# Layer norm folded into the first weights, and the first projection spread over two stages, in a graph and mixture-of-experts kernel

## The chip, the cores and the metric

The kernel runs on one core of a Trainium2 chip. The metric is the device time of one execution in microseconds (us). The engines are TensorE (PE, with its weight loads PEld), VectorE (DVE), ScalarE (ACT), GpSimd (POOL) and SyncE (SP), which mostly issues transfers. Each runs its own list of instructions in order, and they wait for each other on semaphores.

## What is computed

Rows x are 6250 x 256, in 49 tiles of 128 rows. Two graph convolutions over 200,000 edges and a decoder give one residual, a mixture of eight experts beside a shared one gives a second. The part that the change touches is the start of the first convolution:

```
xn = (x - mean(x)) / sqrt(var(x) + 1e-5)                # row by row
deg = segment_sum(ew, dst); dis = rsqrt(deg) where deg > 0
h = xn @ W1                                             # 256 -> 64
out = segment_sum(dis[src] * ew * dis[dst] * h[src], dst) + b1
h = relu(out); z = relu(gcn_conv(h, W2, b2))
x = x + sigmoid(relu(z @ Wd1 + bd1) @ Wd2 + bd2)
x = x + shared_expert(norm(x)) + routed_experts(norm(x))
```

The sums over edges are matrix products: for each tile of 128 destination rows the kernel builds a dense adjacency tile of 128 x 6272 from one-hot encodings of the edges' ends, and multiplies it with the table g1 = dis * h.

## The kernel before

The program is a row of stages, with a barrier of all engines between two.

**Stage 1** (lines 190 to 538) sorts the edges into windows. SP loads the edge arrays, DVE and ACT build records of 12 bytes (`R`), SP stores them to memory and then loads x (`x_first` for tiles 0 to 41, `x_last` for the rest). DVE builds sample one-hots (line 399), PE adds them to a histogram (499), DVE makes the start of each of 25 windows of it (420), and POOL fetches the windows with 25 indirect transfers (320). Windows are then worked off in seven batches: DVE `own` (455), row moments of some tiles of x (444, 447), ACT `split` (332 to 341), DVE `rest` (464), PE turns the six fields (528), ACT and DVE copy them (354, 472). A last chain on DVE makes `rstd` and `nmr` (480 to 482), and with them the row scale and shift of the layer norm.

**Stage 2** (lines 610 to 935) begins with a phase of its own, called the early phase here. A group `gg` of keys is built by DVE in three instructions (`build`, 679 to 683), PE makes two units of sums of it (32 matmuls, line 819, 16 per unit), and ACT evicts each unit (772). There are four groups per tile. The first eight groups (`EARLY`) belong to tiles 0 and 1, and between them the projection of the x rows is put in: 25 pairs of row tiles, three pairs or four behind each group. For a pair, ACT normalises two tiles (`normalise`, 753), PE transposes them (`turn_x`, 828, four instructions), DVE copies the result from PSUM (`copy_x`, 690), PE multiplies it with `gw1` (`project`, 837, four matmuls, shown as eight passes), and ACT scales the 128 x 64 results by `dis` into g1 (`keep`, 761). After the first group DVE finishes the degrees (`mdeg`, 707 to 712) and PE turns `dis` (878), on which the first `keep` and the wide copy `disW` rest.

From tile t = 2 on, the **steady loop** takes a tile at a time: four groups of sums of tile t, and between them the product of tile t - 2 with g1 in three parts (`multiply`, 851), with a fold (`add_halves`, 862, 864) and the next layer's product (869) of tile t - 3. At t = 3 stands the handling of edges that no window covered (`Missed`, named m1): SP loads edge records (563), DVE makes indices and a one-hot (577 to 584), POOL gathers rows of the g1 table from memory (569), PE multiplies them (606), and DVE adds them (721, 726). At least one pass of this always runs. The gather needs the g1 table stored (line 928), and that store needs all 25 pairs kept. SP stores finished adjacency tiles (`tile_out`, 918).

## Time and profile before

| | us |
|---|---|
| median of 3 runs (2187.74 to 2192.66) | 2190.05 |
| profiled execution | 2191.47 |
| its span | 2189.7 |
| first unit of sums starts | 100.02 |
| first unit of the steady loop starts | 180.18 |
| a steady tile | 13.61 |

Times inside the span count from its start. A timeline row gives the start, the duration of what was merged into the row, the engine, the line, what was written from what, and in brackets the idle time ahead of it and what ended it. Durations of a merged row overlap the next row a little, so the distance between two starts is the better price of a repeated step.

### The profile page before, as it was taken

To read this page: it belongs to the slowest core of one execution; us is meant where nothing else is said; L and a number is where in the kernel's file an instruction comes from. 1 tells how busy PE (TensorE), PEld (TensorE's weight loads), DVE (VectorE), ACT (ScalarE), POOL (GpSimd) and SP (SyncE) were. 2 spreads that over 40 slices of the span, in tenths; PEclk is the share of its full clock that TensorE was granted. 3 is DMA by queue.
4 is the path that set the end of the run, shared out by engine and by line. 5 is a ranking of instruction groups with operands and counts; after the bars stand their busy time and mean duration, and the time that the engine had idled before them with its cause. 6 is when DMAs were issued, how large, how long until landed. Compare 5 with 4: busy or idle time off the path is not lost. (4 is left out here: it accounts for less than half of the span.)

```text
span 2189.7 us, 59507 instructions
## 1 busy us (share of the span) xinstructions
PE 1950.5 (89%) x25363; PEld 1862.2 (85%) x25363; DVE 1359.9 (62%) x2715; ACT 1027.5 (47%) x1938; POOL 361.9 (17%) x322
## 2 busy tenths in 40 slices
PE   1487999999999995599999999986999999999994
PEld 1376999999999995499999999986999999999994
DVE  6856999999999992244444444444444445454442
ACT  2664555555555551243433434334554555555552
POOL 4100000000000000011212212125222332232221
PEclk9998999999999998799999999978999999999997
DMA  8134555555555557999898888514223332332225
GB/s 266 38 119 149 237 237 237 237 237 237 237 237 237 237 244 248 375 399 359 339 336 324 332 323 336 214 39 114 43 43 85 79 83 47 78 82 44 43 46 139
DMA packets 108554, 423.58 MB, mean 193 GB/s; under 512 B 23497, under 2 KB 80345, under 8 KB 89309
## 3 DMA queue, kind: packets, MB, share of 16 engines
q1 hardware_dynamic: 80797, 372.01, 44.1%
q0 software_dynamic: 26432, 47.57, 10.0%
q8 instruction: 166, 2.72, 0.5%
q10 hardware_dynamic: 1120, 0.97, 0.2%
q14 instruction: 39, 0.32, 0.0%
HBM read 222.52 MB, written 204.38 MB: 195 GB/s over the span
## 5 line engine op out<-in xcount | busy, mean ns | idle before, releaser
L772 ACT ACTIVATE adj<-psum,evict_scale 128x784 f32<-128x784 f32 x392 | 338.0, 912 | 323.5 <-PE psum L819 323.0
L819 PE MATMUL psum<-key_weight,eq_low 128*128 128x98 f16 x6272 | 344.8, 213 | 20.5 <-DVE key_weight L683 20.4
L819 PEld LDWEIGHTS psum<-key_weight,eq_low 128*128 128x128 f16 x6272 | 317.6, 99 | 49.7 <-issue 24.3
L683 DVE TENSOR_TENSOR key_weight<-eq_high,weights 128x3136 f16<-128x3136 f16 x196 | 350.1, 1786 | 0.0
L971 PE MATMUL psum<-w_parts,h_parts_routed 128*128 128x256 f32 x2544 | 325.3, 289 | 15.6 <-DVE h_parts_routed L989 15.6
L971 PEld LDWEIGHTS psum<-w_parts,h_parts_routed 128*128 128x128 f32 x2544 | 315.6, 196 | 17.0 <-DVE h_parts_routed L989 17.0
L960 PE MATMUL psum<-x_parts_routed,w_parts 128*128 128x256 f32 x2544 | 316.3, 285 | 2.7 <-DVE x_parts_routed L1616 2.7
L851 PE MATMUL psum<-adj,g 128*64 128x128 f32 x4802 | 314.4, 277 | 0.0
L960 PEld LDWEIGHTS psum<-x_parts_routed,w_parts 128*128 128x128 f32 x2544 | 311.2, 193 | 3.3 <-DVE x_parts_routed L1616 3.3
L851 PEld LDWEIGHTS psum<-adj,g 128*64 128x64 f32 x4802 | 279.2, 138 | 6.2
L989 DVE TENSOR_TENSOR h_parts_routed<-gelu_out_routed,h_parts_routed 128x512 fp32r<-128x512 f32 x212 | 146.3, 693 | 217.9 <-ACT h_parts_routed L983 217.8
L1524 POOL DMA_INDIRECT result_sums<-ysb,marks_of_rows x106 | 174.0, 1641 | 444.6 <-ACT ysb L1599 418.9
L680 DVE TENSOR_TENSOR eq_low<-iota,src_low 128x2048 f16<-128x2048 f16 x196 | 239.0, 1219 | 0.0
L1599 ACT ACTIVATE ysb<-y_biased,row_weights 128x256 f32<-128x256 f32 x106 | 48.2, 502 | 295.7 <-DVE y_biased L1642 295.7
L979 ACT ACTIVATE gelu_out_routed<-psum,b1t 128x256 f32<-128x256 f32 x424 | 173.9, 460 | 7.5 <-PE psum L960 7.4
L1144 PE MATMUL psum<-adj,g 128*32 128x128 f32 x4802 | 154.5, 278 | 17.0 <-DMA adj<-adjacency 17.0
L960 PE MATMUL psum<-x_parts_shared,w1s_parts 128*128 128x256 f32 (+1 forms) x1200 | 157.9, 293 | 0.8 <-ACT gelu_out_shared L979 0.8
L1144 PEld LDWEIGHTS psum<-adj,g 128*32 128x32 f32 x4802 | 139.5, 111 | 20.1 <-DMA adj<-adjacency 18.4
L960 PEld LDWEIGHTS psum<-x_parts_shared,w1s_parts 128*128 128x128 f32 x1200 | 153.3, 198 | 1.0 <-ACT gelu_out_shared L979 1.0
L971 PE MATMUL psum<-w2s_parts,h_parts_shared 128*128 128x256 f32 x1176 | 148.0, 286 | 0.0
L989 DVE TENSOR_TENSOR h_parts_shared<-gelu_out_shared,h_parts_shared 128x512 fp32r<-128x512 f32 (+1 forms) x100 | 68.2, 682 | 124.6 <-ACT h_parts_shared L983 124.6
L971 PEld LDWEIGHTS psum<-w2s_parts,h_parts_shared 128*128 128x128 f32 x1176 | 143.6, 193 | 0.0
(282 smaller groups left out, 1907.5 us busy)
## 6 DMA issues: line engine op xcount, KB each, us to landing
adjacency<-adj SPq DMA_DIRECT2D x49, 3136.0 KB, 10.7
adj<-adjacency SPq DMA_DIRECT2D x49, 1600.0 KB, 10.2
adj<-adjacency SPq DMA_DIRECT2D x49, 1536.0 KB, 7.2
xin<-expert_rows SPq DMA_DIRECT2D x54, 260.0 KB
x<-in_x_dram SPq DMA_DIRECT2D x24, 256.0 KB, 10.5
result_sums<-x SPq DMA_DIRECT2D x24, 256.0 KB, 3.1
raw_up<-in_L_ffn_W1p_dram POOLq DMA_DIRECT2D x6, 1024.0 KB, 5.5
raw_down<-in_L_ffn_W2p_dram POOLq DMA_DIRECT2D x6, 1024.0 KB, 8.5
```

Of the source, the lines that this page charges most:

```text
L680: v.tensor_tensor(eqlo[b][:, :, :, :], iota2[:, :, :].unsqueeze(1).broadcast_to([P, g8, P, 2]), key(klo, P), ALU.is_equal)
L683: v.tensor_tensor(KW[b][:, :, :, :, :], eqhi[b][:, :, :, :].unsqueeze(1).broadcast_to([P, 4, g8, NB, 2]), w, ALU.mult).then_inc(s_key, 1)
L772: act.activation(o, sums_of.rearrange("p b (k h) -> p h b k", h=NB), ACT.Copy, scale=evs[:, :]).then_inc(s_ev, 1)
L819: last = pe.matmul(o, eqlo[b][:, q, :, r], KW[b][:, 2 * w:2 * w + 2, q, :, r], start=(w == 0), stop=(w == 1))
L851: last = pe.matmul(bank[6][h * H:(h + 1) * H, 0:P], g1[:, hb, :], A[t % 3][:, hb, :], start=(hb < 2), stop=True, skip_group_check=True)
L960: last = pe.matmul(o[:, (f % KQ) * UT:(f % KQ) * UT + W], w1[:, wp, k, f * P:(f + 1) * P], self.x[:, xp, k, 0:W], start=(n == 1), stop=(n ...
L971: last = pe.matmul(self.y[h][:, 0:D], self.h[:, hp, f, h * P:(h + 1) * P], w2[:, wp, f, :], start=(f == 0 and n == 0), stop=(f == KF - 1 a ...
L979: last = act.activation(self.g[:, f, 0:W], self.up_bank(u, q)[:, (f % KQ) * UT:(f % KQ) * UT + W], ACT.Gelu, bias=b1t[:, e * KF + f:e * KF ...
L989: v.tensor_tensor(self.h[:, LOWER, f, 0:W], self.g[:, f, 0:W], self.h[:, UPPER, f, 0:W].bitcast(f32), ALU.subtract).then_inc(self.s_hr, 1)
L1144: last = pe.matmul(o[L * (hb % 4):L * (hb % 4) + L, :], g2[:, hb, :], A[t % 2][:, hb, :], start=(hb < 4), stop=True, skip_group_check=True)
L1524: pool.indirect_dma_start(out=acc_dram, out_offset=bass.IndirectOffsetOnAxis(ap=meta[:, h, 0:1].bitcast(u32), axis=0), in_=ysb[:, h, :], i ...
L1599: last = act.activation(ysb[:, h, :], ysum[:, h, :], ACT.Copy, scale=wcur[:, h:h + 1])
```

## The change

The layer norm is linear in x but for the row scale: subtracting a row's mean and multiplying with W1 is the same as multiplying x with W1 from which each column's mean was taken. So the new kernel centres `gw1` once (PE sums its columns, DVE subtracts), multiplies raw rows, and puts `rstd * dis` (now in `nmr`) on the 64 results. `normalise` is gone. Twelve of the 25 pairs (`PRE`) are multiplied in stage 1, their results kept raw in g1, and scaled by one DVE instruction in stage 2; the 13 that are left follow single units of sums, one pair after each unit. The copies of turned rows are ACT's in place of DVE's. Loads of x are split: two parts go ahead of the records' store, the others behind the first batch of windows. The windows are worked off in eight batches (2, 3, 4, 4, 4, 4, 3, 1) in place of seven, the moments of tiles 0 to 11 stand ahead of them, and the chain for `rstd` inside the last one. In the steady loop the missed edges' indices are POOL's, the table's store is issued by ACT, `post(0)` stands ahead of the missed edges on DVE, and a third of tile 1's product between their matmul and their last wait on PE. SP issues `disW` and the missed edges' load ahead of the first adjacency store.

```diff
+    sizes = [2, 3] + [CC] * ((CB - 6) // CC) + [(CB - 6) % CC] * ((CB - 6) % CC > 0) + [1]
...
+        PRE = 12
...
+        def turn(pe, k):
+            for j, t in enumerate(pairs_of[k]):
+                for i in range(KD):
+                    last = pe.transpose(bank[4 + k % 2][:, i * 2 * P + j * P:i * 2 * P + (j + 1) * P], x_of(t)[:, i * P:(i + 1) * P], ident[:, :])
+            return last
+
+        def project(pe, k):
+            for j in range(len(pairs_of[k])):
+                for i in range(KD):
+                    last = pe.matmul(bank[6 + k % 2][:, j * H:(j + 1) * H], xt[:, k % 2, i, j * P:(j + 1) * P], gw1_t[:, i, :], start=(i == 0), stop=(i == KD - 1))
+            return last
+
+        def copy_turned(act, k):
+            w = P * len(pairs_of[k])
+            return act.activation(xt[:, k % 2, :, 0:w], bank[4 + k % 2].rearrange("p (k c) -> p k c", k=KD)[:, :, 0:w], ACT.Copy)
+
+        def keep_raw(act, k):
+            n = len(pairs_of[k])
+            return act.activation(g1[:, 2 * k:2 * k + n, :], bank[6 + k % 2][:, 0:n * H].rearrange("p (j h) -> p j h", h=H), ACT.Copy)
...
+                sp.wait_ge(s_ew, 48)
+                x_part(0)
+                x_part(1)
                 sp.wait_ge(s_rf, 1)
...
-                for k, (a, b) in enumerate(xpart[:-1]):
-                    sp.dma_start(xa[:, a:b, :], x[a * P:b * P, :].rearrange("(b p) d -> p b d", p=P)).then_inc(s_x[k], 16)
+                sp.wait_ge(s_g[0], 16 * sizes[0])
+                x_part(2)
+                x_part(3)
...
+                for k in range(PRE + 1):
+                    if k < PRE:
+                        act.wait_ge(s_pt, k + 1)
+                        if k >= 2:
+                            act.wait_ge(s_pp, k - 1)
+                        copy_turned(act, k).then_inc(s_pc, 1)
+                    if k >= 1:
+                        act.wait_ge(s_pp, k)
+                        keep_raw(act, k - 1).then_inc(s_pk, 1)
...
+                v.wait_ge(s_gw, 16)
+                v.wait_ge(s_sumw, 1)
+                for i in range(KD):
+                    last = v.scalar_tensor_tensor(out=gw1_t[:, i, :], in0=bank[3][:, 0:H], scalar=-1.0 / D, in1=gw1_t[:, i, :], op0=ALU.mult, op1=ALU.add)
+                last.then_inc(s_mid1, 1)
...
+                row_pairs(0, 3)
+                pe.wait_ge(s_oh, 1)
+                histogram(0, SMP // 2)
+                row_pairs(3, 4)
+                pe.wait_ge(s_oh, 2)
+                histogram(SMP // 2, SMP).then_inc(s_hist, 1)
                 pe.wait_ge(s_hc, 1)
                 pe.matmul(bank[0][:, P:P + CB], tri[:, :], hist[:, :], start=True, stop=True)
                 pe.matmul(bank[1][:, 0:CB], ones[:, :], hist[:, :], start=True, stop=True).then_inc(s_pre, 1)
                 pe.wait_ge(s_ext, 1)
                 pe.transpose(bank[2][0:1, 0:P], mm[:, 0:1], ident[:, :]).then_inc(s_extt, 1)
+                row_pairs(4, 7)
                 pe.wait_ge(s_extm, 1)
                 pe.matmul(bank[2][:, P:P + 1], ones[0:1, :], mrow[:, 0:1], start=True, stop=True).then_inc(s_exb, 1)
+                row_pairs(7, PRE + 1)
+                pe.wait_ge(s_pk, PRE)
...
+                    pool.tensor_copy(self.parts[:, :], half_words[:, 0:2]).then_inc(self.s_part, 1)
+                    pool.wait_ge(self.s_part, t + 1)
+                    pool.sem_inc(s_mark, 1)
+                    pool.tensor_scalar(self.idx[:, :], self.parts[:, 1:2], float(P), self.parts[:, 0:1], ALU.mult, ALU.add).then_inc(self.s_idx, 1)
...
-                v.tensor_tensor(dis[:, :], dis[:, :], tmp[:, :], ALU.mult).then_inc(s_g1, 1)
-                for gg in range(EARLY):
-                    if gg >= 1:
-                        build(gg)
-                    for k in early_pairs(gg):
-                        copy_x(k)
+                link(v.tensor_tensor(dis[:, :], dis[:, :], tmp[:, :], ALU.mult))
+                v.tensor_tensor(nmr[:, :], dis[:, :], rstd[:, :], ALU.mult).then_inc(s_g1, 1)
+                for gg in range(1, EARLY):
+                    build(gg)
+                    if gg == 2:
+                        v.wait_ge(s_g1, 1)
+                        v.wait_ge(s_hcopy, 1)
+                        raw = g1[:, 0:2 * PRE + 2, :]
+                        v.tensor_tensor(raw, raw, nmr[:, 0:2 * PRE + 2].unsqueeze(2).broadcast_to([P, 2 * PRE + 2, H]), ALU.mult).then_inc(s_raws, 1)
...
+                copy_x(PRE)
+                for u in range(2 * EARLY):
+                    evict(u)
+                    if u == 1:
                         act.wait_ge(s_dt, 1)
                         act.activation(disT[:, :], bank[7][0:NB, P:2 * P], ACT.Copy).then_inc(s_dr, 1)
-                    for k in early_pairs(gg):
-                        if k + 2 < NPAIR:
-                            normalise(k + 2)
-                        keep(k)
+                    if u + 1 < LEFT:
+                        copy_x(PRE + u + 1)
+                    if u < LEFT:
+                        keep(PRE + u)
+                    if u == LEFT - 1:
+                        act.wait_ge(s_hcopy, LEFT)
+                        act.wait_ge(s_raws, 1)
+                        act.dma_start(g1_dram.rearrange("(b p) c -> p b c", p=P), g1[:, :, :]).then_inc(s_st1, 16)
...
+                turn_x(PRE)
+                for u in range(2 * EARLY):
+                    sum_unit(u)
+                    if u == 0:
                         sum_degrees()
-                    for k in early_pairs(gg):
-                        if k + 1 < NPAIR:
-                            turn_x(k + 1)
-                        if k == 1:
-                            pe.wait_ge(s_dr, 1)
-                        project(k)
+                    if u == 1:
+                        turn_dis()
+                    if u + 1 < LEFT:
+                        turn_x(PRE + u + 1)
+                    if u == 1:
+                        pe.wait_ge(s_dr, 1)
+                    if u < LEFT:
+                        project_x(PRE + u)
                 for t in range(AHEAD, NB + AHEAD + 1):
                     if t < NB:
                         build(t * GPT)
                     if t == AHEAD + 1:
                         half_sums(pe, m1, bank[7])
+                        multiply(t - AHEAD, 0)
...
-                tile_out(0)
-                sp.wait_ge(s_n, UNDER)
+                sp.wait_ge(s_t, CLEAR - PRE + 1)
                 sp.dma_start(disW[:, :, :], dis_dram.unsqueeze(0).broadcast_to([P, NB, P])).then_inc(s_dw, 16)
-                sp.wait_ge(s_hcopy, NPAIR)
-                sp.dma_start(g1_dram.rearrange("(b p) c -> p b c", p=P), g1[:, :, :]).then_inc(s_st1, 16)
                 m1.load(sp)
-                for t in range(1, NB):
+                for t in range(NB):
```

On PE in the early phase, before, from the matmul that turns `dis` on: a group of keys is 32 matmuls in one piece, and three pairs stand between two groups (`x_turned` is a pair's turned rows, `gw_sb` the first weights).

```order
L878 MATMUL psum<-ident,dis 49x128
L828 MATMUL psum<-ident,x_normed 128x128 x4
L837 MATMUL psum<-gw_sb,x_turned 128x64 x4
L828 MATMUL psum<-ident,x_normed 128x128 x4
L837 MATMUL psum<-gw_sb,x_turned 128x64 x4
L828 MATMUL psum<-ident,x_normed 128x128 x4
L837 MATMUL psum<-gw_sb,x_turned 128x64 x4
L819 MATMUL psum<-key_weight_64,eq_low_60 128x98 x32
```

The same place after:

```order
L958 MATMUL psum<-ident,dis 49x128
L197 MATMUL psum<-ident,x_first 128x128 x4
L203 MATMUL psum<-gw_sb,x_turned 128x64 x4
L899 MATMUL psum<-key_weight_64,eq_low_60 128x98 x16
L197 MATMUL psum<-ident,x_first 128x128 x4
L203 MATMUL psum<-gw_sb,x_turned 128x64 x4
L899 MATMUL psum<-key_weight_64,eq_low_60 128x98 x16
```

One pair now stands between two units of 16 matmuls, the rows turned are x itself, and the pattern ends after 13 pairs.

On PE in stage 1, before, the whole program ahead of the first windows:

```order
L499 MATMUL psum<-sample_high,sample_low 128x25 x104
L503 MATMUL psum<-histogram,tri 128x25
L504 MATMUL psum<-histogram,ones 128x25
L506 MATMUL psum<-ident,extreme 1x128
L508 MATMUL psum<-extreme_row,ones 128x1
L528 MATMUL psum<-ident,windows 128x128 x8
```

And after, from the centring of the weights to the search for the extreme weight:

```order
L554 MATMUL psum<-gw_sb,ones 128x64 x2
L197 MATMUL psum<-ident,x_first 128x128 x8
L203 MATMUL psum<-gw_sb,x_turned 128x64 x4
L197 MATMUL psum<-ident,x_first 128x128 x4
L203 MATMUL psum<-gw_sb,x_turned 128x64 x4
L577 MATMUL psum<-sample_high,sample_low 128x25 x52
L197 MATMUL psum<-ident,x_first 128x128 x4
L203 MATMUL psum<-gw_sb,x_turned 128x64 x4
L577 MATMUL psum<-sample_high,sample_low 128x25 x52
L586 MATMUL psum<-histogram,tri 128x25
L587 MATMUL psum<-histogram,ones 128x25
L589 MATMUL psum<-ident,extreme 1x128
```

Four pairs are turned and three projected before the histogram is whole; eight turned and nine projected follow, three of each ahead of the matmul for the extreme's row (line 592, before 508) and the others ahead of the first windows (line 614, before 528).

On ACT in the early phase, before, behind the copy of the turned `dis`:

```order
L790 ACTIVATE dis_rows<-psum 49x128
L753 ACTIVATE x_normed<-x_first,nmr,rstd 128x256 x2
L761 ACTIVATE g_52<-psum,dis 128x64 x2
L753 ACTIVATE x_normed<-x_first,nmr,rstd 128x256 x2
L761 ACTIVATE g_52<-psum,dis 128x64 x2
L753 ACTIVATE x_normed<-x_first,nmr,rstd 128x256 x2
L761 ACTIVATE g_52<-psum,dis 128x64 x2
L772 ACTIVATE adj_53<-psum,evict_scale 128x49x16 x2
```

And after:

```order
L866 ACTIVATE dis_rows<-psum 49x128
L208 ACTIVATE x_turned<-psum 128x512
L839 ACTIVATE g_52<-psum,nmr 128x64 x2
L850 ACTIVATE adj_53<-psum,evict_scale 128x49x16
L208 ACTIVATE x_turned<-psum 128x512
L839 ACTIVATE g_52<-psum,nmr 128x64 x2
L850 ACTIVATE adj_53<-psum,evict_scale 128x49x16
```

Each unit now brings ACT one eviction, one copy of a turned pair (a DVE instruction before) and one keep.

## Rows read from the trace of the kernel before

**Rows 1.** busy time by windows: us, PE, PEld, DVE, ACT, POOL busy, PEclk, DMA share, GB/s

```profile
150.00:175.00 25.00, 18.64 (x188) 17.80 (x188) 14.24 (x16) 16.49 (x39) 2.71 (x1) 0.86 0.21 80
...
225.00:250.00 25.00, 25.00 (x435) 23.38 (x434) 24.99 (x25) 14.12 (x19) 0.00 (x0) 1.00 0.53 224
```

**Rows 2.** timeline of PE, early phase: dis, pairs, units, and the steady loop

```profile
108.08 0.45 PE L878 MATMUL psum<-ident,dis 128*49 128x128 f32 x1 [4.02 <-DVE dis L712]
...
113.22 1.06 PE L828 MATMUL psum<-ident,x_normed 128*128 128x128 f32 x4
...
114.08 1.81 PE L837 MATMUL psum<-gw_sb,x_turned 128*128 128x64 f32 x8
...
115.93 2.80 PE L819 MATMUL psum<-key_weight,eq_low 128*128 128x98 f16 x32
...
122.08 0.66 PE L828 MATMUL psum<-ident,x_normed 128*128 128x128 f32 x4
...
122.58 1.00 PE L837 MATMUL psum<-gw_sb,x_turned 128*128 128x64 f32 x8
...
143.92 1.75 PE L819 MATMUL psum<-key_weight,eq_low 128*128 128x98 f16 x32 [1.69 <-DVE key_weight L683]
...
180.18 2.62 PE L819 MATMUL psum<-key_weight,eq_low 128*128 128x98 f16 x32 [2.54 <-DVE key_weight L683]
```

**Rows 3.** granted clock by windows of PE: us, PE busy, PEclk, DMA share, GB/s

```profile
112.00:116.00 4.00, 3.96 (x21) 1.00 0.01 4
...
136.00:140.00 4.00, 4.00 (x30) 0.57 0.47 201
```

**Rows 4.** timeline of PE: second half of the histogram, and the first unit of stage 2

```profile
25.86 1.57 PE L499 MATMUL psum<-sample_high,sample_low 128*128 128x25 f16 x52 [1.97 <-DVE sample_low L399]
...
100.02 2.79 PE L819 MATMUL psum<-key_weight,eq_low 128*128 128x98 f16 x32 [7.40 <-DVE key_weight L683]
```

**Rows 5.** timeline of DVE, stage 1: first windows, first moments, the chain for rstd and nmr

```profile
42.37 0.40 DVE L455 SCALAR_TENSOR_TENSOR own_weight<-windows,chunk_dst 128x128 f32<-128x128 f32 x1 [9.39 <-DMA windows<-edge_records,window_start]
...
44.87 4.01 DVE L444 BATCH_NORM_STATS2 stat<-x_first 128x6 f32<-128x256 f32 x12
...
90.67 0.18 DVE L480 TENSOR_SCALAR tmp<-mv 128x49 f32<-128x49 f32 x1
...
93.55 0.21 DVE L482 SCALAR_TENSOR_TENSOR nmr<-mv,rstd 128x49 f32<-128x49 f32 x1
```

**Rows 6.** timeline of POOL and PE around the missed edges

```profile
195.25 0.95 POOL L569 DMA_INDIRECT edge_message_c<-g_table,edge_src_c  x1 [33.98 <-DVE edge_src_c L577]
...
203.08 0.48 PE L606 MATMUL psum<-edge_onehot_c,edge_message_c 128*64 128x64 f32 x4 [6.92 <-DMA edge_message_c<-g_table,edge_src_c]
...
221.92 0.43 PE L862 MATMUL psum<-scaled_halves,fold_halves 128*64 128x128 f32 x2
```

**Rows 7.** timeline of ACT and POOL, stage 1: edge weights landed, first window

```profile
12.23 3.53 ACT L326 ACTIVATE records<-weight_rows 128x1664 f32<-128x1664 f32 x1 [10.13 <-DMA weight_rows<-in_edge_weight_dram]
...
32.20 1.19 POOL L320 DMA_INDIRECT windows<-edge_records,window_start  x1 [5.54 <-DVE windows L424]
```

**Rows 8.** what the trace says of line 268, the loads of x

```profile
DMA to landing us min/median/max: 7.7/15.9/19.8
```

**Rows 9.** timeline of DVE, early phase: one group of keys, then a turned copy

```profile
140.47 0.56 DVE L679 TENSOR_TENSOR eq_high<-iota,src_high 128x784 f16<-128x784 f16 x1
...
142.08 1.78 DVE L683 TENSOR_TENSOR key_weight<-eq_high,weights 128x3136 f16<-128x3136 f16 x1
143.78 0.69 DVE L690 COPY x_turned<-psum 128x512 f32<-128x512 f32 x1
```

**Rows 10.** timeline of ACT, early phase: one eviction, and the keep of a pair

```profile
128.05 0.91 ACT L772 ACTIVATE adj<-psum,evict_scale 128x784 f32<-128x784 f32 x1 [0.39 <-PE psum L819]
...
130.01 0.52 ACT L761 ACTIVATE g<-psum,dis 128x64 f32<-128x64 f32 x2
```

**Rows 11.** transfers: line names, engine, KB, median us to landing

```profile
g_table<-g SPq DMA_DIRECT2D x1, 1568.0 KB, 9.0
```

205 lines of the change are left out of this document (106 added, 99 removed).

## The prediction

> **What bounds the kernel now.** I read the busy time by windows first. In the steady loop PE and DVE are both busy all the time [rows 1]; the change touches nothing there, so what is gained or lost ahead of it is passed on whole, and nothing can be won inside it. In the early phase (100 to 180 us) no engine is full: in 150 to 175 PE is busy 18.6 of 25 us, DVE 14.2, ACT 16.5, and the granted clock is 0.86 [rows 1]. Then I went through the timelines of that phase engine by engine. Each group of units is bound by a round trip: DVE copies the last turned pair of a group only when PE has made it, and builds the next group's keys around these copies; PE reaches the next unit before its keys and idles (1.69 us ahead of the unit at 143.92) and the granted clock falls to 0.57 in 136 to 140, the low level of 1.2 GHz for most of it [rows 2, 3]. Stage 1 is bound from 42.37 on by DVE, which starts when the first windows land, after 9.39 us of idleness; PE does almost nothing there [rows 4, 5]. At the missed edges PE idles 6.92 us for the gather [rows 6]. So there are three terms: stage 1, early phase, gather.
>
> **Term 1, stage 1.** Removed from DVE behind the first windows: the moments of 12 tiles, 4.01 us and their aggregation, some 0.9 us, which now stand where DVE idled. Added: PE's 12 pairs, in the order list ahead of things that others wait for. A pair's price on PE I take as the distance between starts: at the low clock a turn is 114.08 - 113.22 = 0.86 and a projection 1.81 less 0.2 of overlap = 1.60; at the high clock 122.58 - 122.08 = 0.50, and 1.00 less 0.12 = 0.88 [rows 2]. The loads of x wait for the edge weights (12.2 us, [rows 7]); the quickest load of x landed 7.7 us after its issue [rows 8], so the first pair starts near 20.0. Until the histogram is whole PE has 4 turns, 3 projections and twice 1.6 us of histogram [rows 4]: 3.4 + 4.8 + 3.2 = 11.4, so 31.4 in place of 25.86 + 1.57 = 27.4. That is 4.0 us later for the first window on POOL, which started at 32.20 [rows 7]: 36.2. But the first batch is two windows and not four, with nothing of x in their way, and so lands near 41 to 43, where it landed before (42.37). The records' store comes behind two parts of x in the queue; POOL had idled 5.54 us for DVE with the store landed [rows 7], so a store later by about that is covered, and if it is later still each us counts.
> Next, 8 turns and 9 projections are left, and with them some 2.4 us of small matmuls: 21.3 + 2.4 at the low clock ends at 55.1, 11.9 + 2.4 at the high clock at 45.7. ACT starts its `split` only behind them, and DVE's first `rest` needs it, 1.6 us later. Before, that `rest` started at 44.87 + 4.01 + 0.9 = 49.8 and DVE ran without a gap to 90.67 [rows 5], 40.9 us. Now two more chunks of `own` are to come (1.2), six tiles of moments less (2.6), an eighth batch more (0.6), and the chain for `rstd`, 2.9 us to 93.76, stays DVE's: 43.0 from the first `rest` to where 93.8 stood. At the high clock 45.7 + 1.6 + 43.0 = 90.3 (3.5 earlier), at the low clock 99.7 (5.9 later). I take a value between, since the pairs are long enough to be started at one level and ended at the other: **+1 us, from -3.5 to +6**. This term turns a free resource (PE) into the one that is waited for.
> First the row: from 108.3 to 115.9 PE ran pairs back to back, and still each instruction took the long durations, which are the same as in 136 to 140 where the grant is recorded as 0.57; the record for 112 to 116 says 1.00, so I go by the durations and call it 1.2 GHz [rows 2, 3]. Behind the dense unit at 115.93 the pairs run at the 2.4 GHz durations. The Trainium skill (TensorE: Matmul & The Clock Gate, "What's actually happening") says that activity releases the throttle and idleness brings it back; by that rule alone the pairs would soon run fast and this term would be -3.5. The rows disagree for pairs without a unit between them.
>
> **Term 2, the early phase.** Times are in the frame where the first unit starts at 100.0. Before, the degrees' matmul came behind two units and a pair's turn, and `dis` was there at 108.08 (PE then had waited 4.02 us, so the matmul was done at 104.06) [rows 2]. Now it follows one unit: a half of 2.80 is 1.40, then 0.57, so 102.0, and the same chain of DVE gives `dis` and the new product for `nmr` (0.2) at 106.2. The other unit, a turn and a projection lie under that wait. Turning `dis`, one turn and one projection then take PE to 109.2; DVE builds the next keys in 143.78 - 140.47 = 3.3 us [rows 9], to 109.5. Then 11 steps of unit, turn and projection follow with no wait: at the low clock 1.40 + 0.86 + 1.60 = 3.86, at the high clock 0.87 + 0.50 + 0.88 = 2.25. With a dense unit in each step I expect the clock to rise after two steps: 7.7 + 9 x 2.25 = 28.0, to 137.5. Three units more, 2.6: the steady loop's first unit starts at 140.1 in place of 180.18. **-40 us.**
> What could be later than PE: DVE builds a group per two steps, 3.3 us against 4.5; from 106.2 eight groups and the scaling of 128 x 1664 numbers (1.9, by the reduction of as many in stage 1, an estimate) end at 134.5, which is the floor. ACT has per step an eviction 0.91, a copy 0.69 (DVE's price for it, taken for ACT) and a keep 0.52, 2.1 us less overlaps of 0.1 each, against 2.25 [rows 9, 10]: near, but under. At the low clock throughout, 11 x 3.86 + 4.2 = 46.7 ends at 156.2: **from -45.7 (DVE's floor) to -24**. The 25 pairs of normalising on ACT, some 27 us, vanish; they were hidden in part, and I count nothing for them beyond this.
>
> **Term 3, the missed edges.** From 180.18 to 221.92 [rows 2, 6] is 41.7 us. Now the table's store is issued when the last pair is kept, near 138, and lands after 9.0 us [rows 11] or a little more beside the adjacency stores; POOL computes the indices itself and gathers at once near 148 to 151, and the transfer took 203.08 - 196.2 = 6.9 us, so it is there at 155 to 158. PE wants it after tile 2 (13.0 us) and one group (1.7), at 154.9: 0 to 3 us of the wait stay, I take 2. Then come 0.5 of matmuls, a third of a product (2.1), the fold (0.8), DVE's next keys (1.5 of waiting), and 10.9 us of groups and products to the next fold: 14.7 + 2 + 0.5 + 2.1 + 0.8 + 1.5 + 10.9 = 32.5. **-9 us, from -11 (no wait left) to -1 (the whole wait stays).** POOL's two instructions cost under 1 us there and lie under the store.
>
> **Sum.** +1 - 40 - 9 = -48, against the profiled execution of 2191.47: 2143.5. The median lies 1.4 below it, so 2142.
>
> **Rivals.**
> A, the clock stays low in both places: term 1 is +6, term 2 is -24, with -9 that is 2163. For it speaks that 7.6 us of pairs did not raise the clock, against it that a unit did at once. 5%.
> B, the clock is high from the start, as the skill's rule would have it. From rows: term 1 -3.5, and the two slow steps cost 2 x 1.61 less: 2142 - 4.5 - 3.2 = 2134. 12%.
> C, the gather stays exposed, since the table's store, `disW` and two adjacency stores of 3.1 MB want the same queues between 120 and 150: up to 8 us more, 2150. 13%.
> D, slower: ACT's in-order list closes a ring. If evict, copy and keep don't overlap PE's work, a step is unit 1.40, eviction 0.91, turn 0.86, copy 0.69, projection 1.60, keep 0.52 and two hand-overs of 0.39 [rows 10]: 6.8 us. Thirteen of them, three units and the 9.5 us ahead are 101.6 against 80.2, so +21 + 1 - 9 = +13, 2203. It ends slower from a step of 5.7 us on. Two banks for the turned rows, two for the results, and the turn issued a step ahead speak against it. 3%.
> E, something I don't see, outside the range on the gaining side or beyond A: 5%. The forecast itself (2135 to 2150): 62%.
>
> **The numbers.** A measurement of this kernel can tell about 0.2%, 4.4 us. Everything but D and part of E lies far beyond that on the faster side: faster 0.96, same 0.01, slower 0.03. The range takes in the forecast, B and C and most of the way to A: 2132 to 2160.
>
> **What would show it.** Right: the first unit of stage 2 near 101, the first of the steady loop near 141, no wait of PE for keys between them, less than 3 us of wait for the gather, the second fold near 174. Wrong: in stage 1 a first `rest` later than 57; in the early phase PE waiting for ACT's copies or keeps; long durations of pairs beyond the third step; a steady tile that is no longer as full on PE and DVE as before.

## The result and the profile after

| | us |
|---|---|
| before, median of 4 runs | 2191.36 (2187.74 to 2193.89) |
| after, median of 4 runs | 2155.93 (2153.19 to 2164.59) |
| ratio | 0.9844, 95% interval 0.9822 to 0.9866 |
| profiled execution after | 2154.11, span 2152.4 |
| forecast | 2142, range 2132 to 2160 |

The change makes the kernel faster. By the two profiled executions it is 37.4 us (2191.47 to 2154.11), where 48 were forecast. The steady loop moves as one piece: from the second fold on, tiles follow each other every 13.61 us in both kernels, so the second fold's start (221.92 before, 185.66 after, 36.26 earlier) tells nearly everything, and its way there splits into the prediction's three terms.

| term | from, to | before | after | measured | forecast |
|---|---|---|---|---|---|
| 1, stage 1 | start, first unit | 100.02 | 107.77 | +7.75 | +1 (-3.5 to +6) |
| 2, early phase | first unit, first steady unit | 80.16 | 36.75 | -43.4 | -40 (-45.7 to -24) |
| 3, missed edges | steady unit, second fold | 41.74 | 41.14 | -0.6 | -9 (-11 to -1) |

The busy time by windows of the kernel after, to be read against [rows 1, 3] (us, PE, PEld, DVE, ACT, POOL busy, granted clock, DMA share, GB/s):

```profile
150.00:175.00 25.00, 15.33 (x224) 14.37 (x223) 13.61 (x19) 6.54 (x9) 1.46 (x3) 0.80 0.62 234
225.00:250.00 25.00, 25.00 (x434) 23.46 (x432) 24.99 (x24) 13.74 (x20) 0.00 (x0) 1.00 0.62 259
110.00:115.00 5.00, 4.70 (x32) 4.45 (x33) 3.53 (x17) 1.68 (x4) 0.00 (x0) 0.50 0.01 3
115.00:120.00 5.00, 3.88 (x41) 3.74 (x40) 5.00 (x6) 2.62 (x7) 0.00 (x0) 0.90 0.02 5
```

In 225 to 250 nothing has changed: PE and DVE are full. In 150 to 175 PE is less full than before (15.3 of 25 us against 18.6), for another reason: this window now holds the wait for the gather, not row pairs.

PE's timeline of the kernel after, answering to [rows 2, 4, 6]:

```profile
37.97 1.81 PE L203 MATMUL psum<-gw_sb,x_turned 128*128 128x64 f32 x8
...
50.95 2.00 PE L203 MATMUL psum<-gw_sb,x_turned 128*128 128x64 f32 x16
53.31 0.43 PE L614 MATMUL psum<-ident,windows 128*128 128x128 f16 x4 [0.37 <-ACT g L212]
...
107.77 1.49 PE L899 MATMUL psum<-key_weight,eq_low 128*128 128x98 f16 x16 [3.52 <-DVE key_weight L764]
...
114.68 0.45 PE L958 MATMUL psum<-ident,dis 128*49 128x128 f32 x1 [0.30 <-DVE nmr L787]
...
117.99 0.95 PE L899 MATMUL psum<-key_weight,eq_low 128*128 128x98 f16 x16 [1.12 <-DVE key_weight L764]
118.78 0.61 PE L197 MATMUL psum<-ident,x_first 128*128 128x128 f32 x4
119.23 1.00 PE L203 MATMUL psum<-gw_sb,x_turned 128*128 128x64 f32 x8
...
144.52 1.75 PE L899 MATMUL psum<-key_weight,eq_low 128*128 128x98 f16 x32 [1.38 <-DVE key_weight L764]
...
168.64 0.48 PE L697 MATMUL psum<-edge_onehot_c,edge_message_c 128*64 128x64 f32 x4 [9.11 <-DMA edge_message_c<-g_table,edge_src_c]
...
185.66 0.43 PE L940 MATMUL psum<-scaled_halves,fold_halves 128*64 128x128 f32 x2
```

Stage 1: the projections take 1.8 us each up to 51 (the row at 50.95 is two of them, in 2.00, so 1.0 each), so ten of twelve ran at the 1.2 GHz durations, and the copies that ACT's `split` stands behind are over only at 53. The early phase: from 118 on a unit, a turn and a projection (0.93, 0.61, 1.00) follow each other every 2.07 us with hardly a gap. The missed edges: PE stands 9.11 us for the gather, 6.92 before.

DVE's timeline of the kernel after, answering to [rows 5]:

```profile
40.33 0.16 DVE L482 COPY extreme<-psum 128x1 f32<-128x1 f32 x1 [5.89 <-PE psum L592]
...
54.87 0.88 DVE L515 SCALAR_TENSOR_TENSOR weight_parts<-own_weight,exponents,weight_parts 128x256 f16<-128x256 f32 x2 [4.78 <-ACT weight_parts L384]
...
99.51 0.17 DVE L539 TENSOR_REDUCE covered<-psum 128x1 f32<-128x8 f32 x1 [0.16 <-PE psum L617]
...
101.25 0.27 DVE L545 TENSOR_SCALAR deg_natural<-psum,covered 128x48 f32<-128x48 f32 x1 [1.12 <-PE psum L621]
...
103.17 0.14 DVE L772 TENSOR_SCALAR trip_counts<-miss 1x1 f32<-1x1 f32 x1 [1.53 <-PEq L173]
...
103.41 2.45 DVE L774 CAST trips<-trip_counts 1x2 int32<-1x2 f32 x1
103.48 2.38 DVE L775 TENSOR_REDUCE fold_halves<-ident 128x64 f32<-128x128 f32 x1
103.68 2.18 DVE L760 TENSOR_TENSOR eq_high<-iota,src_high 128x784 f16<-128x784 f16 x1
```

DVE waits 5.89 us for a scalar product (line 592) that stands in PE's order list behind pairs, and 4.78 us for ACT's `split`. At 103.41 a conversion of two numbers takes 2.45 us, where before it took 0.15.

POOL's timeline of the kernel after:

```profile
103.13 2.71 POOL L819 MEMSET missed_first<- 128x3136 f32 x1 [36.11 <-POOLq L173]
160.21 0.19 POOL L657 CAST edge_src_parts_c<-edge_rows_c 128x2 f32<-128x2 f16 x1 [54.37 <-issue]
...
161.74 1.01 POOL L663 DMA_INDIRECT edge_message_c<-g_table,edge_src_c  x1 [0.83 <-POOL edge_src_c L660]
```

The transfers issued between 100 and 200 us (line names, engine, KB, median us to landing), answering to [rows 11]:

```profile
adjacency<-adj SPq DMA_DIRECT2D x5, 3136.0 KB, 10.8
dis_wide<-dis_scratch SPq DMA_DIRECT2D x1, 3136.0 KB, 11.6
g_table<-g ACTq DMA_DIRECT2D x1, 1568.0 KB, 18.1
...
edge_message_c<-g_table,edge_src_c POOLq DMA_INDIRECT x1, 6.5
```

The table's store took 18.1 us, 9.0 before. It was issued at 140.75. The adjacency store of tile 0 (issued at 130.41, landed after 15.6 us) was then under way until 146.0, and that of tile 1 (144.12, 12.5 us) until 156.6. disW's copy (125.67, 11.6 us) had landed at 137.3, ahead of it.

### The profile page after: what moved, and what is told of

Its sections match the earlier page's. It is cut to its first block and busy times, and to the rows that moved or that the text cites. A ratio compares the mean times of both kernels' runs of the same rounds, so it can differ in the third digit from the quotient of the medians.

```text
span 2152.4 us, 59474 instructions
## 1 busy us (share of the span) xinstructions
PE 1952.0 (91%) x25367; PEld 1864.6 (87%) x25367; DVE 1346.4 (63%) x2693; ACT 1016.7 (47%) x1910; POOL 365.6 (17%) x326
## 3 DMA queue, kind: packets, MB, share of 16 engines
q0 software_dynamic: 26432, 47.57, 10.2%
## 5 line engine op out<-in xcount | busy, mean ns | idle before, releaser
L1051 PE MATMUL psum<-w_parts,h_parts_routed 128*128 128x256 f32 x2544 | 322.4, 287 | 15.6 <-DVE h_parts_routed L1069 15.6
L1224 PEld LDWEIGHTS psum<-adj,g 128*32 128x32 f32 x4802 | 140.9, 112 | 17.4 <-DMA adj<-adjacency 15.4
## 6 DMA issues: line engine op xcount, KB each, us to landing
adjacency<-adj SPq DMA_DIRECT2D x49, 3136.0 KB, 10.7
adj<-adjacency SPq DMA_DIRECT2D x49, 1600.0 KB, 10.2
x<-in_x_dram SPq DMA_DIRECT2D x24, 256.0 KB, 10.5
```

The costliest lines, as they stand in the source:

```text
L1051: last = pe.matmul(self.y[h][:, 0:D], self.h[:, hp, f, h * P:(h + 1) * P], w2[:, wp, f, :], start=(f == 0 and n == 0), stop=(f == KF - 1 a ...
L1224: last = pe.matmul(o[L * (hb % 4):L * (hb % 4) + L, :], g2[:, hb, :], A[t % 2][:, hb, :], start=(hb < 4), stop=True, skip_group_check=True)
```

## The experiments

Stage 1 is the same code in most of the kernels below, and yet its first unit starts between 97 and 110 us. One table shows why; each row is read from one profiled execution. "Pairs fast from" is the time in us at which the first-layer projections go over from 1.81 to 1.00 us (in warm and bestg one or two near 30 us were slow again). The early phase and the missed edges are the stretches of the table above.

| kernel | pairs fast from | first unit | early phase | missed edges | gather wait | table's store |
|---|---|---|---|---|---|---|
| queue | never | 109.31 | 38.3 | 39.9 | 7.86 | 10.9 |
| memset | never | 109.27 | 36.8 | 41.2 | 9.14 | 18.1 |
| idxhold1 | never | 109.31 | 37.7 | 38.5 | 6.44 | 13.5 |
| dvecopy | never | 109.87 | 48.3 | 40.4 | 8.33 | 17.4 |
| pre10 | never (10 pairs) | 104.56 | 82.5 together with the next | | 11.06 | 18.2 |
| after | 51 | 107.77 | 36.8 | 41.1 | 9.11 | 18.1 |
| idx | 45 | 105.17 | 38.5 | 42.6 | 10.60 | 21.2 |
| eidx | 38 | 102.09 | 38.7 | 40.3 | 8.31 | 18.1 |
| hold | 30 | 100.02 | 38.2 | 40.8 | 8.74 | 9.7 |
| ghold | 30 | 100.28 | 38.2 | 35.1 | 2.31 | 10.7 |
| warm | 20 | 97.52 | 38.2 | 40.4 | 8.40 | 18.3 |
| bestg | 20 | 98.36 | 36.8 | 32.8 | 0.96 | 10.7 |

Whole times that differ by less than a few us therefore say little of an edit made behind stage 1; the stretches between milestones do. Behind the second fold the 13 profiled kernels took 1966.7 to 1973.3 us more, also where an edit has no part there; this spread was not followed further. The early phase has a spread of its own: 36.8 us where the clock had risen by the third unit, 37.7 to 38.7 where it rose a step later, as in hold:

```profile
112.43 1.70 PE L203 MATMUL psum<-gw_sb,x_turned 128*128 128x64 f32 x8
```

**Holding the adjacency stores back (hold).** Is the table's store late because the adjacency stores share its way?

```
+                sp.wait_ge(s_st1, 16)
                 for t in range(NB):
                     tile_out(t)
```

> The changed kernel, but SP waits until the g1 table's store has landed before it issues the first adjacency store. Theory (contention): in the changed kernel the table's store took 18.1 us because disW and the adjacency stores of tiles 0 and 1, 3.1 MB each, were moved in the same time; alone it takes the 9.0 us of before. It lands near 150 instead of 160, the gather is issued near 151, PE waits less than 2 us instead of 9.11 for it, the second fold (186 in the changed kernel) comes near 178, and the whole is 7 to 9 us shorter. Rival (the store is slow by its form or by ACT's queue): it still takes about 18 us, the first adjacency stores come at 160, ACT waits for them to free its tiles, and the time is the same or up to 10 us longer.

Measured: 2156.22 us (2148.48 to 2160.01), ratio 0.9851 [0.9835, 0.9868]. The table landed after 9.7 us, so the contention is real. But PE still waited 8.74 us for the gather, where less than 2 was expected, since the gather did not start at once. POOL and DVE of this kernel:

```profile
145.29 6.21 POOL L657 CAST edge_src_parts_c<-edge_rows_c 128x2 f32<-128x2 f16 x1 [47.21 <-issue]
...
152.84 1.01 POOL L663 DMA_INDIRECT edge_message_c<-g_table,edge_src_c  x1 [0.83 <-POOL edge_src_c L660]
```

```profile
149.67 1.78 DVE L764 TENSOR_TENSOR key_weight<-eq_high,weights 128x3136 f16<-128x3136 f16 x1
```

A conversion of 128 x 2 numbers took 6.21 us (0.19 in the kernel after) and ended at 151.50, within 0.1 us of where DVE's run of key builds, all with two inputs in SBUF and with no gap between them, ends. What the store gained, POOL lost. The Trainium skill (SBUF — State Buffer, "SBUF: two separate sides") says that DVE operations with two SBUF inputs and GpSimd's reads take a shared port pair by an exclusive lock, whoever is second being blocked. These rows agree that POOL was blocked; the lock is told of one instruction, and here POOL stayed blocked over a run of several.

**The table's store on another queue (queue).** The same question, by taking the store from ACT's queue to SP's, between tile 0 and tile 1.

```
-                        act.dma_start(g1_dram.rearrange("(b p) c -> p b c", p=P), g1[:, :, :]).then_inc(s_st1, 16)
...
+                tile_out(0)
+                sp.wait_ge(s_hcopy, LEFT)
+                sp.wait_ge(s_raws, 1)
+                sp.dma_start(g1_dram.rearrange("(b p) c -> p b c", p=P), g1[:, :, :]).then_inc(s_st1, 16)
```

> The changed kernel, but the g1 table's store is issued by SP, between the adjacency stores of tiles 0 and 1. Contention theory: only the rest of tile 0's store and of disW is ahead of it, tile 1's is behind it, so it lands 10 to 13 us after its issue, and 5 to 8 us of the wait for the gather go. Rival (bytes of the x rows and disW ahead are what delays it, or the form of the store): 16 us or more as in the changed kernel, and the second fold stays at 184 to 187.

One run, 2157.95 us. The store landed after 10.9 us, as expected. But POOL's conversion took 4.42, and the gather wait was 7.86, 1.25 less than in the kernel after, where 5 to 8 less were expected. The same two facts again.

**Filler products ahead of the first pair (warm).** Is +7.75 in stage 1 the clock?

```
+                for i in range(24):
+                    pe.matmul(bank[1][:, 0:2 * P], iota2[:, :, 0], iota2[:, :, :].rearrange("p a b -> p (a b)"), start=True, stop=True)
```

> The changed kernel with 24 matmuls of 128x256 f16 added on PE between the sum of the weights' columns and the first pair, where PE idled 5.4 us; their result is not used. Theory (a dense stretch raises the clock and pairs then keep it, as behind the units of the kernel before): the pairs of stage 1 take 0.61 and 1.00 us instead of 1.06 and 1.81, the twelve are done near 44 to 47 instead of 53, and the first unit of stage 2 starts 6 to 8 us earlier. Rival (pairs or the histogram in between drop the clock again): a few pairs are short, the rest long, and less than 2 us are won.

Measured: 2148.10 us (2145.42 to 2148.31), 0.9809 [0.9792, 0.9825]. PE's timeline of this kernel, which may be compared with that of the kernel after:

```profile
20.77 1.08 PE L203 MATMUL psum<-gw_sb,x_turned 128*128 128x64 f32 x8 [0.34 <-ACT x_turned L208]
...
22.13 1.00 PE L203 MATMUL psum<-gw_sb,x_turned 128*128 128x64 f32 x8
...
29.91 1.81 PE L203 MATMUL psum<-gw_sb,x_turned 128*128 128x64 f32 x8
...
33.82 1.00 PE L203 MATMUL psum<-gw_sb,x_turned 128*128 128x64 f32 x8
...
40.69 1.96 PE L203 MATMUL psum<-gw_sb,x_turned 128*128 128x64 f32 x16
```

From the first pair on a projection takes 1.0 us, but for one near 30, and the last ends at 42.65 in place of 52.95. The first unit came at 97.52, 10.25 us earlier, more than the 6 to 8 expected, and near the 96.5 of the prediction's high clock; the early phase was 1.5 longer and the missed edges 0.7 shorter. So it was the clock. The four runs lie within 2.9 us, those of the kernel after within 11.4. The other kernels, without the fillers, stand in the same order: never, 109.3 to 109.9; level risen at 51, 45, 38 and 30 us, 107.8, 105.2, 102.1 and 100.0 to 100.3.

**Ten pairs in the prologue (pre10).** `PRE = 10` in place of 12.

> The changed kernel with 10 pairs in stage 1 and 15 in the early phase. Theory (stage 1 is bound by PE's pairs at 2.46 us each): the windows' work starts 4.9 us earlier, near 48, and the first unit of stage 2 near 103 instead of 107.8; in the early phase two more pairs cost 2.6 us on PE, of which 1.8 lie under the waits for keys; the whole is 2 to 5 us shorter. Rival (stage 1 is bound by DVE from the first windows on, pairs are cover): stage 2 starts at the same time, and the whole is 1 to 3 us longer.

Measured: 2156.77 us (2156.15 to 2160.97), 0.9853 [0.9837, 0.9870]. Stage 1 was 3.2 us shorter (104.56; 4.7 against the kernels of 12 pairs that never sped up either), but the second fold came at 187.04, 1.4 later than in the kernel after: two more pairs between the units push the table's store to 143.49, and the gather wait grows to 11.06. The kernels of 12 pairs that never sped up had that fold at 187.2 to 187.5 (queue, memset), so nothing was won where 2 to 5 us were expected: two pairs less in stage 1 only moved their work to the early phase.

**POOL's clear of `missed_first` behind dis (memset).** Is it what makes DVE's conversion take 2.45 us?

```
+                pool.wait_ge(s_dt, 1)
                 pool.memset(missed1[:, :, :], 0.0).then_inc(s_clear, 1)
```

> The changed kernel, but POOL clears the missed sums only when PE has turned dis, and not at the start of stage 2. Theory (POOL's clearing, 2.71 us at 103.13, kept DVE's copy of the trip counts from its data for 2.3 us, and SP and the degrees' matmul wait for that copy): the copy takes 0.15 us again, the first unit comes 3.9 us after the stage's first instruction on DVE instead of 4.6, the degrees' rows are issued 2 us earlier, and the time from the stage's start to the turned dis is 1.5 to 2 us shorter. Rival (the long durations are a matter of the record): nothing moves.

One run, 2159.93 us. DVE's timeline of this kernel:

```profile
105.32 0.14 DVE L772 TENSOR_SCALAR trip_counts<-miss 1x1 f32<-1x1 f32 x1 [1.54 <-PEq L173]
...
105.56 0.16 DVE L774 CAST trips<-trip_counts 1x2 int32<-1x2 f32 x1
105.63 0.27 DVE L775 TENSOR_REDUCE fold_halves<-ident 128x64 f32<-128x128 f32 x1
105.83 0.55 DVE L760 TENSOR_TENSOR eq_high<-iota,src_high 128x784 f16<-128x784 f16 x1
```

The conversion takes 0.16 us, the reduction 0.27 (2.38 with the clear beside it), eq_high 0.55 (2.18). From `trip_counts` (line 772) to the first unit it is 3.95 us, 4.60 in the kernel after and 3.95 before. So the clear costs 0.65 us. From `trip_counts` to the turned dis it is 10.87 us, 11.51 in the kernel after, so 0.64 shorter where 1.5 to 2 were expected. The whole is 5.8 us above the kernel after in the profile, but 1.5 of that lie ahead of the first unit (the pairs never sped up) and the rest behind the second fold, where the edit has no part.

**Turned copies on DVE again (dvecopy).** Does the gain of the early phase come from the round trip that is gone? `copy_v` is the same copy, issued on DVE behind each build of keys.

```
-                    if u + 1 < LEFT:
-                        copy_x(PRE + u + 1)
...
+                    for k in (PRE + 2 * gg, PRE + 2 * gg + 1):
+                        if k < NPAIR:
+                            copy_v(k)
```

> The changed kernel, but DVE copies the turned pairs of the early phase, as before, each after the keys of its units' group. Theory (the round trip that bound the early phase of the kernel before ran through DVE's in-order list): PE waits for keys again, 1 to 2 us per group, and the steady loop starts 8 to 16 us later as counted from the first unit (36.8 us in the changed kernel). Rival (it was the normalising on ACT and the groups of three pairs that cost the time): at most 4 us later, since 12 copies of 0.69 us fit into DVE's list, which had waits of 1.4 us.

Measured: 2167.57 us (2161.35 to 2171.25), 0.9868 [0.9846, 0.9889]. The early phase is 48.3 us in place of 36.8. The waits of PE in this kernel (engine, line, waited for, us in total, times, longest) in 110 to 158, then the waits of DVE:

```profile
PE psum L908 <- DVE key_weight L764: 11.6, 6, 3.5
```

```profile
DVE x_turned L771 <- PE psum L197: 5.6, 5, 1.9
```

PE waits for keys and DVE for PE's turned pairs, the ring of [rows 2], back in its old place. Of PE's 11.6 us, 3.51 lie ahead of the first unit, as in the kernel after. Inside the phase, the wait ahead of the first steady unit (1.57, at 158.18) counted in, PE waits 9.6 us for keys, against 2.9 in the kernel after. The longest of these waits, and a projection behind it:

```profile
134.53 0.96 PE L908 MATMUL psum<-key_weight,eq_low 128*128 128x98 f16 x16 [3.00 <-DVE key_weight L764]
...
135.77 1.59 PE L203 MATMUL psum<-gw_sb,x_turned 128*128 128x64 f32 x8
```

So 11.5 of the 43.4 us that this term won hang on ACT making the copies: 6.7 are waits, and some 4 (an estimate from the rows between 117 and 140) are units and pairs at the long durations, which in the kernel after stop at 117. The rest of the 43.4, half of the pairs gone from the phase, dis earlier, and no normalising, no run here takes apart.

**Indices ahead of the store (idx, idxhold1).** POOL converts the indices before it waits for the table. In both kernels disW's copy goes to ACT's queue; idxhold1 also holds tile 1's store until the table has landed.

```
-                pool.wait_ge(s_st1, 16)
...
+                    if stored is not None:
+                        pool.wait_ge(stored, 16)
                     pool.indirect_dma_start(out=self.msg[:, :], out_offset=None, in_=self.table,
...
+                    if u == CLEAR - PRE:
+                        act.wait_ge(s_wide, 16)
+                        act.dma_start(disW[:, :, :], dis_dram.unsqueeze(0).broadcast_to([P, NB, P])).then_inc(s_dw, 16)
```

> The changed kernel, but SP loads the missed edges' rows ahead of disW (which ACT issues now), and POOL works out their indices before it waits for the g1 table's store. Theory (POOL's small instruction is kept from its data while DVE builds keys back to back: it took 6.21 us with the first adjacency stores held back and 4.42 with the store on SP's queue, each time ending within 0.3 us after DVE's last instruction): the indices are made in an earlier gap of DVE, near 12 to 25 us after the first unit, and the gather starts within 0.5 us after the table's store has landed, instead of 2.8 us; the second fold comes 2 to 3 us earlier as counted from the first unit of the steady loop. Rival (the time from landing to gather is the cost of the instructions themselves): the gather starts no earlier and POOL shows the same 1.5 us.

> As idx, and SP holds back the adjacency store of tile 1 until the table's store has landed. Theory (two waits in a row stood between the last pair and the gather, the slow store and POOL's blocked instruction): with both gone the store lands 10 to 13 us after its issue, the gather starts at once, and PE's wait for it is 0 to 3 us instead of 9.11; from the first unit of the steady loop to the second fold it is 33 to 36 us instead of 41.1, and the whole is 5 to 8 us shorter than the changed kernel. Rival (the transfer of the gathered rows itself is what is late): the wait stays over 5 us.

Measured: idx 2158.16 us in one run, idxhold1 2155.18 us (2154.06 to 2160.50), 0.9819 [0.9802, 0.9835]. In idx the gather was issued 0.8 us behind the table's landing, where it was 2.9. But disW now took 17.6 us on ACT's queue and the table behind it 21.2, and the wait grew to 10.60: so this run mixed two edits, and moving disW was a mistake. idxhold1 brought the table to 13.5 us and the wait to 6.44; the gather itself, 6.5 us in the kernel after, then took 10.5, of which 3.54 were its instruction on POOL. Both missed: the wait was expected at 0 to 3, the stretch at 33 to 36 and not 38.5. disW, moved here too, landed at 147.6, beside the table's store of 143.3.

**Indices first, disW left on SP's queue (eidx); tile 1 held until the gather has landed (ghold).** The last three lines are ghold's alone.

```
+                m1.load(sp)
                 sp.wait_ge(s_t, CLEAR - PRE + 1)
                 sp.dma_start(disW[:, :, :], dis_dram.unsqueeze(0).broadcast_to([P, NB, P])).then_inc(s_dw, 16)
-                m1.load(sp)
...
+                tile_out(0)
+                sp.wait_ge(m1.s_msg, 16)
+                for t in range(1, NB):
```

> The missed edges' records are loaded ahead of the wide copy of dis, and GpSimd converts the indices before it waits for the table's store; the gather alone stands behind the store. All transfers stay on the queues of the changed kernel. Transfer theory: the table's store still lands 18 us after its issue, the gather starts at its landing instead of 2.9 us behind it, TensorE's wait for the gather falls from 9.1 to 6.3 us, first steady unit to second fold 41.1 to 38.3, median 2.8 us below the changed kernel. GpSimd theory (its small instructions are what is late): the same wait falls by more, 4 to 6 us. Rival: the gather's descriptors queue behind the adjacency tiles, so an earlier start lands no earlier and the wait stays above 8.

> As the kernel of the early indices, and SyncE also waits until the gather has landed before it issues the store of adjacency tile 1 (tile 0's goes as before). Transfer theory: with tile 1's store out of the way the table lands 10 to 12 us after its issue (18.1 before), the gather 5 to 7 us after that, some 16 to 18 us behind the issue at 140.8; TensorE reaches the one-hot product about 18.8 us behind the issue, so its wait for the gather falls from 9.1 to 0 to 1.5 us, first steady unit to second fold from 41.1 to 32 to 34, median 7 to 9 us below the changed kernel (2147 to 2149 at an unchanged stage 1). Rival ring of three: tile 1's store starts 12 us later, ScalarE waits for its buffer at tile 4 and the gain comes back as a wait for evictions, no change in the median. Rival gather: the gather takes 9 to 10 us beside whatever is left, the wait stays at 3 to 4.

Measured: eidx 2153.56 us (2147.69 to 2160.09), 0.9835 [0.9810, 0.9860]; ghold 2148.14 us (2145.09 to 2153.27), 0.9814 [0.9796, 0.9831]. In eidx the gather was issued 15.2 us behind the first steady unit, 17.2 in the kernel after, and the wait fell by only 0.8 (to 8.31), since the gather took 7.7 us in place of 6.5: the wait stayed above 8, as the third expectation had it, and not at my 6.3, though of its mechanism, a gather that lands no earlier, only these 1.2 us show. ghold brought the table to 10.7 us and the wait to 2.31; first steady unit to second fold fell from 41.1 to 35.1, where 32 to 34 were expected. In 130 to 230 us ACT never waited for a buffer, so the ring of three did not give it back. What is left of the wait stands in POOL's and DVE's timelines of ghold:

```profile
146.26 6.34 POOL L666 DMA_INDIRECT edge_message_c<-g_table,edge_src_c  x1 [26.84 <-DMA g_table<-g]
```

```profile
149.92 1.79 DVE L767 TENSOR_TENSOR key_weight<-eq_high,weights 128x3136 f16<-128x3136 f16 x1
151.62 0.29 DVE L773 TENSOR_TENSOR scaled_halves<-psum,dis_wide 128x128 f32<-128x128 f32 x1
```

The gather's own instruction lasted 6.34 us on POOL, to 152.60, and DVE's last build ended at 151.71. In the kernel after DVE was idle when the gather was issued, and the instruction took 1.01 us. In ghold, bestg and idxhold1 (6.34, 6.29, 3.54 us) it ended 0.87 to 0.89 us behind DVE's last key build, so about its 1.01 us came after it. The Trainium skill (SBUF — State Buffer, "SBUF: two separate sides") describes something near: a DMA issued by GpSimd can't write its descriptors while DVE runs an operation of a two-port mode, such as an f32 copy, and seems blocked by DVE's work. Here DVE's operations were f16 products of two SBUF inputs, and 6.34 against 1.01 us shows that the gather's instruction waits for them too; whether its descriptors or the read of its indices were held up, no run here shows.

**Three edits together (bestg).** Fillers, the clear behind dis, and ghold's edit.

> Three edits together: 24 filler products in f16 ahead of the first row pair, the missed edges' clear behind dis, and the early indices with tile 1's store held until the gather has landed. If the three costs are separate and real: 10.2 us from the first stage (first unit near 97), 0.6 from the clear, 7 to 9 from the gather, so 2137 to 2139 where the kernel with the fillers alone is 2148. If the gather's wait is only moved by the held store: 2147. If the fillers' gain was chance and not the clock: 2146 to 2149 with the first unit near 107.

Measured: **2139.88 us** (2138.16 to 2146.00, 5 runs), 0.9780 [0.9762, 0.9797], below both kernels: the interval lies clear of the 0.9822 to 0.9866 of the kernel after. PE's timeline of this kernel:

```profile
98.36 1.49 PE L906 MATMUL psum<-key_weight,eq_low 128*128 128x98 f16 x16 [2.87 <-DVE key_weight L771]
...
135.12 1.75 PE L906 MATMUL psum<-key_weight,eq_low 128*128 128x98 f16 x32 [1.37 <-DVE key_weight L771]
...
151.08 0.34 PE L704 MATMUL psum<-edge_onehot_c,edge_message_c 128*64 128x64 f32 x4 [0.96 <-DMA edge_message_c<-g_table,edge_src_c]
...
167.96 0.43 PE L947 MATMUL psum<-scaled_halves,fold_halves 128*64 128x128 f32 x2
```

The gains add up: 9.4 us ahead of the first unit, nothing in the early phase, 8.3 at the missed edges; the second fold starts at 167.96, 17.7 before the kernel after. In whole time it is 16.0 us by the medians, 0.9 short of the range expected. Against the fillers alone (warm) the first unit is 0.8 later, since two projections ran slow again, the early phase 1.5 shorter and the missed edges 7.6 shorter, so the clear's 0.65 us is not seen by itself here.

## Why the prediction was right and where it was wrong

**The sum.** The median, 2155.93, lies inside the range of 2132 to 2160, but outside the 2135 to 2150 that had 62%, and 35.4 us of gain came by the medians where 48 were forecast. Terms 1 and 3 missed by 6.75 and 8.4 us the same way, and term 2 gave 3.4 of that back. A and C had each been priced alone. Their costs where they happened, +5 in stage 1 and +8 at the gather, on top of 2142 are 2155 (an estimate from the prediction's own prices): what came is the two together, which no rival was.

**What bounds the kernel.** Held. Steady tiles are unchanged at 13.61 us, and what was won ahead of them came through whole: +7.75 - 43.4 - 0.6 = -36.3 at the second fold, -37.4 in the profiled execution. (1.1 us of the latter lie behind the fold, inside the spread of 6.6 us between kernels there.)

**Term 1, stage 1: sign right, size wrong, the choice inside the range wrong.** The mechanism was named (ACT's `split` behind PE's pairs, PE the engine that is waited for). The step that failed is "I take a value between, since the pairs are long enough to be started at one level and ended at the other": in the kernel after it rose only for the last two projections, 32 us behind the first pair's start. The +7.75 splits into four pieces.

| piece | before | after | |
|---|---|---|---|
| first `rest` | 49.74 | 54.87 | +5.1 |
| first `rest` to `covered` | 43.94 | 44.64 | +0.7 |
| `covered` to `trip_counts` | 2.39 | 3.66 | +1.3 |
| `trip_counts` to first unit | 3.95 | 4.60 | +0.65 |

The first `rest` was forecast at 56.7 for the low clock and came 1.8 earlier, since PE ended its pairs at 52.95 and not 55.1. The second piece was forecast as -1.0. The third and fourth were counted as nothing: the third is for the most part DVE's 1.12 us of idleness for PE's line 621 (101.25), the fourth is POOL's clear, which stood at 158.56 before and now runs beside DVE's first instructions of stage 2. The slow end, +6, was too tight by 1.75 for that reason.

**Term 2, the early phase: right, somewhat better than forecast.** dis was turned 6.9 us behind the first unit (6.2 forecast, 8.1 before); the way to the third unit took 10.2 us, to 117.99 (9.5 forecast). Then the two slow steps that I had allowed did not come: all steps from 118 on ran at the fast durations, and a step took 2.07 us, not 2.25, so the run of steps lasted 21.9 us and not 28.0. At the end PE waited 0.41 and 1.38 us for keys, where I had no wait, 4.7 us in place of 2.6. 10.2 + 21.9 + 4.7 = 36.8 against 40.1. The claim of no key wait was wrong by these three waits (with 1.12 at 117.99), the rest of the step stands; ACT's copy took 0.59 us, under the 0.69 taken from DVE, and ACT stayed under PE. What bounded the phase behind dis is DVE as much as PE: from 114.54 to its last build ahead of the first steady unit it had two gaps, both for PE, 1.35 us in all:

```profile
133.61 0.57 DVE L760 TENSOR_TENSOR eq_high<-iota,src_high 128x784 f16<-128x784 f16 x1 [0.61 <-PE psum L899]
...
137.75 0.57 DVE L760 TENSOR_TENSOR eq_high<-iota,src_high 128x784 f16<-128x784 f16 x1 [0.74 <-PE psum L899]
```

The prediction's floor by DVE was -45.7, and -43.4 came; a faster PE could have won little more.

**Term 3, the missed edges: wrong, 0.4 us beyond the -1 of the range, rival C's mechanism at its full price.** The step that failed is "the table's store ... lands after 9.0 us [rows 11] or a little more beside the adjacency stores": it landed after 18.1, since the row of before came from a stretch with no adjacency store under way but for its last 1.3 us (178.0 to 187.0, the store issued at 185.7). hold, queue and ghold (9.7, 10.9, 10.7) show that the stores are the cause, and ghold, where tile 0's store went as before, that tile 1's is most of it. disW, which C names too, had landed by then. The second step that failed is that POOL's two instructions "cost under 1 us there and lie under the store". They were issued behind the store and not under it: 2.9 us lie between the landing at 158.9 and the gather at 161.74, and where the store lands earlier, DVE's key products hold POOL up for 4.4 to 6.2 us. That is why hold alone won nothing in this stretch. With both mended (bestg) the stretch is 32.8 us, and the forecast was 32.5 with 2 us of wait left; so the working behind the -9 was sound to 1.3 us (bestg's wait is 0.96, and not 2) and its two inputs were not.

**The rivals.** A (clock low in both places) half happened: low in stage 1, high in the early phase, which I had tied together. B's clock in stage 1 did not come by itself. The Trainium skill (TensorE: Matmul & The Clock Gate, "What's actually happening") says that activity releases the throttle; in the kernel after pairs ran for 32 us at 1.81 us a projection, and by that rule alone they were to come down to 1.00 much sooner, so the measurement decides against it here. Behind 24 f16 products it did rise (warm, bestg), and without them at 30, 38, 45, 51 us or never; what decides between these no run here shows. C held. D did not: a step is 2.07 us.

**What would have shown it.** "a first `rest` later than 57" was not reached (54.87), so this sign was set too wide. Of the signs of being right none held as it stood: the first unit came at 107.77 and not near 101, the first steady one at 144.52 and not 141, PE waited three times for keys, 9.11 us for the gather and not under 3, and the second fold came at 185.66 and not 174. The other signs of being wrong did not come.

## What to carry to other kernels

Take a transfer's duration from a row in which the same traffic is under way as there will be after the change: the same 1568 KB landed after 9.0 us alone and 18.1 beside adjacency stores. Filling a free engine ahead of a chain can make the chain wait at that engine's slower clock (10.25 us between warm and the kernel after), so price it there first. Instructions of GpSimd, and the gathers it issues, are better issued early enough that nobody waits for them, since within a run of VectorE operations with two SBUF inputs they lasted up to 6.3 us (a gather's instruction) and 13.2 us (a conversion).

## What the runs showed of the hardware

- Row pairs, with the two halves of the histogram between them (f32 turns, 64-column f32 projections, 25-column f16 products), left PE at the 1.2 GHz durations throughout in four kernels with the same stage 1; in five others the level rose at 30 to 51 us. The recorded granted clock does not show it: the window of 40 to 50 us of the kernel after is recorded at 1.00, with projections at 1.81 us in it:

```profile
40.00:50.00 10.00, 10.00 (x50) 9.99 (x50) 9.46 (x49) 3.32 (x8) 7.56 (x9) 1.00 0.95 317
```

  The Trainium skill (TensorE: Matmul & The Clock Gate, "Seeing it yourself") warns that the recorded clock events have been seen to be unreliable; this row agrees, and durations were the safer reading here.
- A GpSimd instruction on 256 numbers lasted 0.19 us with VectorE idle, and 4.42, 6.21 and 6.55 us beside key builds (queue, hold, ghold). In bestg it lasted longest, and ended at the first gap of 0.61 us in VectorE's work (the rows below). But a gap is not always needed: in idx, idxhold1 and eidx it took 0.67, 0.56 and 3.13 us and ended within 0.1 us of the end of one VectorE operation, with the next already there. What decides that no run here shows.

```profile
110.42 13.21 POOL L661 CAST edge_src_parts_c<-edge_rows_c 128x2 f32<-128x2 f16 x1 [1.94 <-DMA edge_rows_c<-edge_records]
```

```profile
121.79 1.80 DVE L771 TENSOR_TENSOR key_weight<-eq_high,weights 128x3136 f16<-128x3136 f16 x1
124.20 0.57 DVE L767 TENSOR_TENSOR eq_high<-iota,src_high 128x784 f16<-128x784 f16 x1 [0.61 <-PE psum L906]
```

- It goes the other way too: a clear by GpSimd of 2.71 us stretched a conversion of two numbers on VectorE from 0.16 to 2.45 us.
